# The next block's input layer norm, moved ahead of the current block's gate

## The edit

The input layer norm of a block, with its store and its transposed loads, becomes a function `planA`. For block 0 it is called where it stood. For every later block it is called during the block before, behind the mix and ahead of the gate, in the program order of all engines. In the mix, the two subtractions move from VectorE to GpSimd, with waits between the two engines. The buffers' release tokens are set earlier to match.

```diff
+    def planA(it2):
+        rows0a = (it2 // NB) * S + (it2 % NB) * BS
         t_ln = [None] * 4
         t_x1 = [None] * 4
         for j in range(4):
             sl = j % 2
             w = [x_free[sl]] if j < 2 else [t_ln[j - 2]]
             t_x1[j] = dma("sync", "x%d" % sl, xsl[sl][:, :],
-                          xin[rows0 + 128 * j: rows0 + 128 * (j + 1), :], waits=w)
+                          xin[rows0a + 128 * j: rows0a + 128 * (j + 1), :], waits=w)
             t_rs = ln_stats(xsl[sl][:, :], [t_x1[j]])
...
         t_hr = [dmat("sync", "hfm", hfm[:, BS * c:BS * (c + 1)], hstage[:, 128 * c:128 * (c + 1)],
                      waits=[t_hw[-1], buf.get("hfm")]) for c in range(8)]
-        t_hr = [t_hr[-1]] * 8
+        return t_ln, t_hw, [t_hr[-1]] * 8
+
+    pendingA = None
+    for it in range(niter):
...
+            t_ln, t_hw, t_hr = planA(0)
         else:
             t_wo, t_wr = next_wo, next_wr
+            t_ln, t_hw, t_hr = pendingA
...
+        buf["htm"] = t_h2w[-1]
...
-            tdc = cop("vector", lambda e, off=off: e.tensor_sub(
+            tdc = cop("gpsimd", lambda e, off=off: e.tensor_sub(
                 pk2[1][:, 0:BS - 1], hfm[:, off + 1:off + BS], hfm[:, off:off + BS - 1]),
-                waits=t_h2r + [buf.get(("pk", 1)), h2l_cons], tok=True)
+                waits=t_h2r + [buf.get(("pk", 1)), h2l_cons,
+                               t_mixk[-2] if t_mixk else None], tok=True)
...
-                waits=[t_mkc] + wo_users, tok=True)
-            cop("vector", lambda e, off=off, ci=ci: e.tensor_sub(
+                waits=[t_mkc, tdc] + wo_users, tok=True)
+            tcol = cop("gpsimd", lambda e, off=off, ci=ci: e.tensor_sub(
                 mixcol[:, :], hfm[:, off:off + 1], h2last[:, ci:ci + 1]),
-                waits=[h2l_tok])
+                waits=[h2l_tok, t_mixk[-1] if t_mixk else None], tok=True)
             tr0 = cop("vector", lambda e, off=off, ci=ci: e.scalar_tensor_tensor(
                 qx[:, off:off + 1], mixcol[:, :], murb[:, ci:ci + 1],
-                h2last[:, ci:ci + 1], ALU.mult, ALU.add), tok=True)
+                h2last[:, ci:ci + 1], ALU.mult, ALU.add),
+                waits=[tcol], tok=True)
...
+        buf["hfm"] = h2l_tok
+        if it + 1 < niter:
+            pendingA = planA(it + 1)
+
         wr_users = []
```

More of the change, by code:

```diff
@@ L306, in build_core @@
                      waits=[t_hw[-1], buf.get("hfm")]) for c in range(8)]
-        t_hr = [t_hr[-1]] * 8
+        return t_ln, t_hw, [t_hr[-1]] * 8
+    pendingA = None
+    for it in range(niter):
+        s, n = it // NB, it % NB
+        par = n % 2
+        rows0 = s * S + n * BS
+        if it == 0:
+            t_wo = stream_weight("wo", 0, [])
+            t_wr = stream_weight("wr", 1, [])
+            t_ln, t_hw, t_hr = planA(0)
+        else:
+            t_wo, t_wr = next_wo, next_wr
+            t_ln, t_hw, t_hr = pendingA
         t_cos = {}
@@ L589, in build_core @@
         if n == NB - 1:
-            h2l_tok = cop("vector", lambda e: e.memset(h2last[:, :], 0.0), tok=True)
-        else:
-            h2l_tok = cop("vector", lambda e, a=lastap: e.tensor_copy(h2last[:, :], a), tok=True)
+            h2l_tok = cop("vector", lambda e: e.memset(h2last[:, :], 0.0),
+                          waits=t_mixk, tok=True)
+        else:
+            h2l_tok = cop("vector", lambda e, a=lastap: e.tensor_copy(h2last[:, :], a),
+                          waits=t_mixk, tok=True)
+        buf["hfm"] = h2l_tok
+        if it + 1 < niter:
+            pendingA = planA(it + 1)
         wr_users = []
```

## What the kernel has to compute

```python
x = x + layernorm(attn(layernorm(x), Wq, bq, Wk, bk, Wv, bv, Wo, bo))   # x: (32, 2048, 1024) f32
x = x + layernorm(ffn(layernorm(x), W_r, W_k, W_v, mu_r, mu_k))

def attn(h, ...):      # 16 heads of 64, rotary on q and k
    # banded: key j of [previous 512 | own 512] is seen by query i if i <= j <= i + 512
    return softmax(q k / 8, in the band) v @ Wo.T + bo

def ffn(x, ...):
    x_prev = x shifted by one token (zeros first)
    xr = mu_r * x + (1 - mu_r) * x_prev
    xk = mu_k * x + (1 - mu_k) * x_prev
    r = sigmoid(xr @ W_r.T)
    return r * (square(relu(xk @ W_k.T)) @ W_v.T)
```

## Baseline

| | us |
|---|---|
| time, median of 3 runs (lowest, highest) | 6090.84 (6074.89, 6226.55) |
| time of the profiled execution | 6110.17 |
| its span | 6108.5 |
| TensorE matmul busy | 3206.7 (52%) |
| VectorE busy | 3085.5 (51%) |
| ScalarE busy | 1531.7 (25%) |
| GpSimd busy | 873.6 (14%) |
| wait of the first projection matmul (L325) for `hfm` from `hstage`, 16 times | 961.5 |
| issue to landing of an input strip (512 KB), median | 6.0 |

### Profiler output for the unedited kernel

How to read it: one execution, slowest core, us unless ns; L and a number is a source line. 1 busy time by engine, 2 the same in 40 slices (tenths; PEclk the granted TensorE clock), 3 DMA queues, 4 the chain that set the end, 5 groups by cost and what they waited for, 6 DMA issues and landing times.

```text
span 6108.5 us, 51894 instructions; the slowest of 8 cores (6045.1 to 6108.5 us)
## 1 busy us (share of the span) xinstructions
PE 3206.7 (52%) x11840; PEld 1245.8 (20%) x11840; DVE 3085.5 (51%) x4185; ACT 1531.7 (25%) x2881; POOL 873.6 (14%) x644
## 2 busy tenths in 40 slices
PE   0435736357364554845456383662845358364573
PEld 0112212122121221312122131221312123121221
DVE  2564544545464554545546454454545645455444
ACT  0121503215031230512303041140411205132151
POOL 0010211102110120201101011120211102111021
PEclk9958566585666757676566666756667575765756
DMA  6413022130211212012120211302012130221301
GB/s 198 126 42 97 8 72 60 42 97 7 74 58 55 83 34 93 12 59 80 42 86 29 93 27 42 97 21 93 25 49 89 42 97 1 69 70 42 97 4 59
DMA packets 251408, 376.78 MB, mean 62 GB/s; under 512 B 149730, under 2 KB 149730, under 8 KB 251108
## 3 DMA queue, kind: packets, MB, share of 16 engines
q1 hardware_dynamic: 185060, 163.72, 10.2%
q0 software_dynamic: 33792, 134.22, 6.9%
q10 hardware_dynamic: 32256, 75.51, 3.2%
HBM read 264.33 MB, written 75.50 MB: 56 GB/s over the span
## 4 chain that ended last, share of the span: by engine, by line
PE 35%; DVE 27%; ACT 10%; DMA 8%; issue 8%; POOL 5%; SPq 5%; DVEq 1%; ACTq 1%; POOLq 0%
PE pb L462 7%; ACT pk L434 6%; PE pb L325 6%; DVE scr L249 5%; PE pb L602 5%; SPq L173 4%; PE pb L427 4%; DVE ybuf L474 4%; PE pb L376 4%; PE pb L627 4%; DVE ssum L246 3%; DMA xsl<-x 3%; POOL ybuf L538 2%; POOL pk L445 2%; DVE qx L568 2%
## 5 line engine op out<-in xcount | busy, mean ns | idle before, releaser
L474 DVE RECIPROCAL ybuf<-pb 1x512 bf16<-1x512 f32 x256 | 858.1, 3352 | 760.7 <-PE pb L462 732.7
L434 ACT ACTIVATE pk<-pb,neg 128x512 bf16<-128x512 f32 (+3 forms) x1792 | 945.2, 527 | 282.7 <-PE pb L427 26.4
L602 PE MATMUL pb<-WS,qx 128*128 128x512 bf16 x1024 | 289.9, 447 | 1255.9 <-DVE qx L579 1195.2
L427 PE MATMUL pb<-qx,krot 64*128 64x512 bf16 (+3 forms) x1792 | 675.4, 432 | 310.8 <-ACT pk L434 255.9
L325 PE MATMUL pb<-hfm,Wwq 128*128 128x512 bf16 x1024 | 269.1, 423 | 961.5 <-DMA hfm<-hstage 961.5
L462 PE MATMUL pb<-pk,vext 128*65 128x128 bf16 (+3 forms) x2368 | 523.3, 404 | 77.6 <-POOL pk L449 35.2
L445 POOL TENSOR_TENSOR pk<-pk,tri0s 128x512 bf16<-128x512 bf16 x192 | 220.7, 1150 | 1639.1 <-ACT pk L434 1639.1
L449 POOL TENSOR_TENSOR pk<-pk,tri4s 128x512 bf16<-128x512 bf16 x256 | 294.1, 1149 | 879.3 <-ACT pk L434 879.3
L602 PEld LDWEIGHTS pb<-WS,qx 128*128 128x128 bf16 x1024 | 109.5, 111 | 1433.0 <-issue 1367.5
L462 PEld LDWEIGHTS pb<-pk,vext 128*65 128x65 bf16 x2368 | 309.3, 170 | 254.2 <-issue 170.2
L255 ACT ACTIVATE sdt<-vart 128x1 f32<-128x1 f32 x256 | 51.9, 203 | 1197.2 <-DVE vart L252 1196.9
(11 more groups left out here) (89 smaller groups left out, 3830.8 us busy)
## 6 DMA issues: line engine op xcount, KB each, us to landing
xsl<-x SPq DMA_DIRECT2D x128, 512.0 KB, 6.0
WS<-wo_bf POOLq DMA_DIRECT2D x16, 2048.0 KB, 13.6
WS<-wr_bf POOLq DMA_DIRECT2D x16, 2048.0 KB, 18.5
WS<-wk_bf POOLq DMA_DIRECT2D x16, 2048.0 KB, 10.2
WS<-wv_bf POOLq DMA_DIRECT2D x16, 2048.0 KB, 10.3
out<-ybuf ACTq DMA_DIRECT2D x64, 512.0 KB, 2.7
hstage<-htm ACTq DMA_DIRECT2D x64, 256.0 KB, 2.6
cosb<-cosd SPq DMA_DIRECT2D x64, 256.0 KB, 3.9
```

The lines of the kernel that those rows point to most:

```text
L427: qlo=qlo, qhi=qhi: e.matmul(pb[bk][:, qlo:qhi], ksrc[po:po + 64, BS * md + 128 * tc:BS * md + 128 * (tc + 1)], qx[po:po + 64, BS * md + q ...
L434: texp = cop("scalar", lambda e, bk=bk, c=c, qlo=qlo, qhi=qhi, pku=pku: e.activation(out=pku[:, BS * c + qlo:BS * c + qhi], in_=pb[bk][:, ...
L474: t_rc = cop("vector", lambda e, rb=recipb[uslot], ub=ub: e.reciprocal(rb, pb[ub][64:65, :]), waits=[t_av, buf.get(("recip", uslot)), prev ...
L602: ins = e.matmul(pb[bk][:, :], qx[:, BS * ci + 128 * tj:BS * ci + 128 * (tj + 1)], WS[1][:, D * ci + BS * hh:D * ci + BS * (hh + 1)], star ...
```

## Timing with the edit

New time over old: 0.937, so faster.

The median falls from 6088.38 to 5703.9 us; the ratio is 0.937, with a 95% interval of 0.9347 to 0.9393. That is 384 us, or 25.6 us for each of the 15 seams between blocks. Ratios here leave out executions in which one die took over 1% longer than the other at a lower granted clock, or which lie over 1.5% above the fastest, while medians are of all executions, so a median can lie above what its ratio gives.

A forecast was written before the change was run, and what follows sets the result against it. At the seam between blocks VectorE, ScalarE and the DMA queues were taken to set the end, TensorE standing still. Net 41 - 14.4 - 2 = 24.6 us at 15 seams gave 6090.84 - 369 = 5722 us, range 5640 to 5840.

The forecast's parts named there:

- Saved at a seam between two blocks: From GpSimd's last add to the first rotary step: 2425.38 + 3.8 - 2388.15 = 41 us per seam off the path.
- the first 16 projection matmuls: Ahead of the first rotary step on VectorE: 16 matmuls at 20.85/88 us each, about 3.8 us.
- The gate's price: Between mix and gate: four strips take about 20.4 us, gate matmuls cover 6.0, leaving 14.4 us new TensorE idle time.
- Subtractions on GpSimd: In the mix: about 1.15 us against 0.43 on VectorE, at most 5.8 for eight, mostly hidden; 2 us allowed.
- The sum: Net per seam: 41 - 14.4 - 2 = 24.6 us, at 15 seams 369 us.
- The way to a slower kernel: At gate and mix: 9.43 us input strips, some 35 us gate wait, doubled subtraction price; about 6230 us; slower chance 0.03.

## Afterwards

### Why the prediction was right

The forecast was 5722 us and the measured median is 5703.9. **The main cause:** between two blocks the input strips, their layer norm, the store and the transposed loads stood in a chain during which TensorE ran no matmul; done during the block before, they no longer stand there. The projections' wait on TensorE fell by 639 us (961.5 + 1.4 to 277.1 + 46.8), and 245 us came back as a longer wait of the gate (1255.9 to 1500.9). Two experiments show it. With the subtractions back on VectorE, so that the early layer norm is all that differs from the kernel before, the kernel took 5676.5 us: the whole gain is there. With the transposed loads alone put back between the blocks, and all else as changed, it took 6139.7 us, no faster than before the change (6088.4). The strips and the store were not put back alone; that they held some 25 us of each seam (2388.15 to 2413.77) is read from the chain.

- *Saved at a seam between two blocks: 41 us forecast, 42.4 measured.* The first rotary step came 42.6 us after GpSimd's last add of the block before, and comes 0.23 us after it now. The forecast took the first 16 projection matmuls at 3.8 us, the mean of a stretch at a granted clock of 0.94; after standing idle they took 5.4 (2425.38 to 2430.78 us).
- *The gate's price: 14.4 us forecast, 14.9 measured.* Four strips at 4.8 us on VectorE hold up the square roots, and with them the stores and then the sigmoids in ScalarE's queue; the first sigmoid's table load starts 20.3 us after the mix (20.4 forecast). The way there was not quite the one forecast: no strip waited for its transfer, since input strips landed in 4.0 us (median) in place of 6.0, and the last store's issue took that time instead; that 20.4 came out is luck in this one term. With the statistics of the strips left out, the wait for the sigmoids fell by 162 us and the time by 192, to 5512.0 us: what stands before the gate is paid there, but for the 5.8 us that the first 16 gate matmuls cover.
- *Subtractions on GpSimd: 2 us per block forecast as a cost, 1.4 measured at the gate's first wait, for a wrong reason.* The forecast had the next subtraction run beside VectorE's column updates. It starts beside them, but holds them up: a one-column update takes 1.03 us there and 0.22 alone. The price stayed small because VectorE no longer does the two subtractions itself (0.43 and 0.16 us), so a step of the mix went only from 3.16 us to 3.31. That the size came out is luck. With the subtractions back on VectorE and the rest of the change kept, the kernel took 5676.5 us, 27 us less than with them on GpSimd (the intervals of the two ratios overlap).
- *The sum.* 42.4 - 14.9 - 1.4 = 26.1 us per seam, against 24.6 forecast and 384.5 / 15 = 25.6 measured. The forecast had no term for the value projection, which waits 9 us more in all on core 4 and 20 between the two pages.
- *The way to a slower kernel* needed strips at 9.4 us per transfer ahead of the gate and a subtraction at twice its price. Neither came: the transfers there took 4.0 us, away from the weights, and the subtraction 1.04 us, below the 1.15 taken for it.

With extra matmuls ahead of the projections of the kernel before, the clock rose to 0.69-0.70 as well and the time stayed (ratio 0.9985, interval 0.9962 to 1.0007). The Trainium skill, in "TensorE: Matmul & The Clock Gate", section "Why this matters for your kernels", advises to keep TensorE from idling so that it stays at its full rate. The rows agree that the query matmuls are shorter then (416 to 401 ns on core 4), and the time shows that this was worth next to nothing here.

The transposed loads' place matters beyond their own length. Put back between the blocks, beside 4 MB of weights that start at the same time, eight loads took 19.9 us to issue in place of 10.0, and it was 28.1 us from GpSimd's add to the first rotary step; with these weights held until after them it was 20.0 us at the seam looked at, and the profiled execution took 5961.6 us.

### What to carry to other kernels

A chain of load, normalise, store and transposed load between two blocks can be taken off the path by doing it a stage earlier, if its buffer is free by then; look for the stage in which its engine idles, and count what stands behind it in the queues of that stage. Price the moved work by what it holds up there: here 16 of 43 us came back at the gate. An operation moved to GpSimd did not run beside a VectorE instruction that reads two tensors from SBUF, so take the time of such a pair as a sum.

### What the runs showed of the hardware

- A VectorE update of one column (two bf16 tensors in SBUF) that started 0.03 us after a GpSimd subtraction of 1.04 us took 1.03 us in place of 0.22: it ended when GpSimd did, and so in 112 of the 128 cases on core 7 (1.02 us on average; the other 16 met no subtraction). By the Trainium skill, "SBUF — State Buffer", section "Who interferes with whom", a VectorE instruction with two SBUF inputs contends with a GpSimd instruction that reads SBUF, over a pair of ports that works as an exclusive lock; the trace agrees.
- VectorE instructions with one input in SBUF lost nothing beside GpSimd in the same trace: a sum over an f32 strip took 1.22 us with a GpSimd tensor operation running and without, and a product of an SBUF and a PSUM tensor (L492) 0.68 us in both.
- Eight transposed loads took 10.0 us to issue in the kernel before, after the weights, and 19.9 us beside two weight loads of 2 MB; with these weights held back they took 10.1 us again.
- A higher mean granted clock (0.67-0.68 to 0.69-0.70), from extra matmuls in a stretch in which TensorE had been idle, moved the time by less than the runs can measure (ratio 0.9985, interval 0.9962 to 1.0007).
